# A decoder block on Trainium2: the score stage of cross attention on raw row sums with the normalising rate put in later, and the last four pairs of heads of tile 1 token-major

## The chip, the cores and the metric

One Trainium2 chip, all 8 cores. Each core runs the same program on its own batch element (256 tokens of width 128). The time is device microseconds of the slowest core. Three runs of the kernel before gave 47.19, 47.21 and 47.28 us, median 47.21.

## What is computed

```python
x = _layernorm(x + _L0_attn_ref(x, Wq, Wk, Wv, Wg, Wo, g_norm_w))   # retention, 4 heads, gated
x = _layernorm(x + _L0_xattn_ref(x, ctx_1024, w_q, w_k, w_v, w_o))  # cross attention
x = _layernorm(x + _L0_ffn_ref(x, expert_w, expert_b, gate_w, combine_w))  # 8 experts, top 2
...
q = (query @ w_q.T).reshape(B, T_q, 16, 8)
attn = jax.nn.softmax(jnp.einsum('bqhd,bkhd->bhqk', q, k) * scale, axis=-1)
out = jnp.einsum('bhqk,bkhd->bqhd', attn, v).reshape(B, T_q, 128)
return out @ w_o.T
```

`_layernorm` subtracts the mean over the width and divides by sqrt(var + eps). Cross attention has 16 heads of 8 channels over 64 context rows.

## The kernel before

The 256 tokens are two tiles of 128 (`j` = 0, 1). There is one instruction stream for each engine, written out by hand in program order; the engines meet only through semaphores (`s[...]`), each event counting up. PSUM is eight banks of 512 float32 (`bank`). Nothing is planned by a scheduler: an engine that waits holds back all that is written behind it. Nearly every matrix product goes through the helper `mm` (line 684), so rows of the trace are told apart by their operands, moving operand first. A float32 product appears as two records (two passes over the moving columns), a product of `fp32r` operands as one.

The stages. (1) Loads; retention: `ret_scores`, `decayed`, `ret_out`, squares, the rates `rms` (GpSimd, `power`, line 267), gating (`gated`, `scaled` into `og`). (2) While tile 0 is gated, TensorE folds the query weight into the masked keys (`key_bd`, 8 blocks for the 8 pairs of heads; GpSimd L287): `score_w`, 128x1024. It is split into a high and a low `fp32r` part, since `fp32r` products are the fast ones and keep fewer bits. (3) `g_T`, `ret_proj`: the retention's output projection is added to the residual `x` in `sum1_ps`; VectorE takes statistics (`stats1`, `moments`, `variance`), GpSimd the rate (`norm_rate`), VectorE `normalise` gives `x1`; it is transposed (`x1_T`) and split into high and low (`x1_r`). (4) Scores twice: token-major (`x_scores`, high parts alone) for the row maxima (`head_max`, VectorE), and key-major (`x_scores_T`, three products each for 8 pairs of heads, both tiles at once). The maxima are transposed (`max_T`), copied, and `less_max` subtracts them in PSUM by a product with the selector `pick`; then four exponentials of 128x512 (`probsT`). (5) The values: `v_bd` holds for each pair of heads the values and a column of ones, padded to 32 columns (`STRIP`); `av_strips` has `v_bd` as weights, four pairs side by side in 32-column strips of the array; the results are copied and transposed back (`av_T`), divided by the sums (`sums_inverse`, `attended`), transposed (`att_T`) and projected (`x_proj`) onto the residual. (6) The second norm in the same way, `x2_T`, high and low parts; before it the experts' biases are put into the four banks of `z` by products of ones with the split bias row (`biases`, 64 rows of `fp32r`). (7) The experts (`upper`, `lower`), top-two gating, the mix of experts over TensorE and VectorE, `combined`, the third norm and the store.

`keep_warm(to, times)` issues products of a zero tile in bf16 whose results nobody reads; 51 records of the trace are such products.

Splitting the experts' weights (`ffn_r`, 128x1032, a copy and a subtraction) is on VectorE, behind the row maxima; splitting the bias row is on GpSimd.

## Time and profile before

| | |
|---|---|
| median of 3 runs | 47.21 us (47.19 to 47.28) |
| profiled execution, its own time | 47.49 us |
| its span on the slowest core, core 0 | 45.6 us (cores 44.7 to 45.6) |
| busy | PE 38.9, PEld 28.7, DVE 26.7, ACT 19.6, POOL 16.7 us |

PE is TensorE, PEld its weight loads, DVE VectorE, ACT ScalarE, POOL GpSimd. The time of the execution is 1.89 us more than the span: that much lies around it. Times inside the trace count from the span's start on core 0. PE's busy time includes the 8.6 us of the 51 `keep_warm` records.

### The profile page before, as it was taken

The page shows a single profiled execution, that of the slowest core. Times are in us where ns is not written, and L with a number is a line of the kernel's source. Part 1 is how long each engine was busy: PE and PEld are TensorE (multiplying, and loading weights), DVE is VectorE, ACT ScalarE, POOL GpSimd, SP SyncE. Part 2 cuts the span into 40 slices and gives each one's busy share as a digit, 9 for nine tenths or more (in the row PEclk, how much of TensorE's full clock was granted, in tenths as well). Part 3 has the DMA queues.
Part 4 walks back from the last instruction along what each step waited for, and adds up shares of the span by engine and source line. Part 5 has one row for each costly group of instructions (what it writes and reads, how often), then busy time and mean ns, then how long its engine had stood idle before and what let it go on. Part 6 is the DMA issues. An engine that isn't in the chain of part 4 may idle for free.

```text
span 45.6 us, 782 instructions; the slowest of 8 cores (44.7 to 45.6 us)
## 1 busy us (share of the span) xinstructions
PE 38.9 (85%) x257; PEld 28.7 (63%) x257; DVE 26.7 (59%) x95; ACT 19.6 (43%) x45; POOL 16.7 (37%) x32
## 2 busy tenths in 40 slices
PE   0999969599999999999999999999979999895000
PEld 0768725369965978476997856765459889692000
DVE  0000496639537482997999923738745989917620
ACT  0029036310635929208984952078032999230000
POOL 4984521044176304399993000004500029100800
PEclk9999999999999999999999999999999999999855
DMA  0295798620000000000000000000000000000022
GB/s 0 47 295 105 134 235 259 264 105 8 0 0 0 0 14 0 0 7 0 0 0 0 0 0 0 0 0 14 0 0 0 0 0 0 0 0 0 0 58 58
DMA packets 1591, 1.82 MB, mean 40 GB/s; under 512 B 306, under 2 KB 1458, under 8 KB 1588
## 3 DMA queue, kind: packets, MB, share of 16 engines
q1 hardware_dynamic: 868, 1.12, 9.2%
q10 hardware_dynamic: 720, 0.66, 5.0%
q8 instruction: 2, 0.03, 0.3%
q14 instruction: 1, 0.01, 0.1%
HBM read 1.65 MB, written 0.13 MB: 39 GB/s over the span
## 4 chain that ended last, share of the span: by engine, by line
PE 61%; DMA 16%; DVE 6%; ACT 4%; issue 3%; SPq 2%; POOL 1%; POOLq 1%
PE bank L684 56%; DMA query_pack<-query_dram 16%; ACT h_sb L414 2%; DVE ln_stats L447 2%; DVE acc L660 2%; PE bank L864 2%; ACT diag L435 1%; POOL ln_rate L267 1%; POOLq L70 1%; PE bank L792 1%; PE bank L733 1%; SPq L239 1%; PE bank L868 1%; DVE y L463 1%; SPq L238 1%
## 5 line engine op out<-in xcount | busy, mean ns | idle before, releaser
L684 PE MATMUL bank<-warm 128*128 128x256 bf16 x51 | 8.6, 313 | 1.1 <-POOL warm L252 1.1
L267 POOL TENSOR_TENSOR ln_rate<-ln_var,minus_half 128x1 f32<-128x1 f32 x6 | 3.2, 545 | 13.6 <-DVE ln_var L458 13.6
L684 PEld LDWEIGHTS bank<-warm 128*128 128x128 bf16 x51 | 5.5, 113 | 2.7 <-POOL warm L252 1.1
L684 PE MATMUL bank<-ffn_r,x_r 128*128 128x512 f32 (+1 forms) x18 | 3.7, 351 | 0.3 <-ACT x_r L404 0.3
L471 DVE TENSOR_TENSOR by_cos<-bank,rope_pack 128x256 f32<-128x256 f32 x2 | 0.8, 422 | 5.2 <-PE bank L684 5.2
L447 DVE BATCH_NORM_STATS2 ln_stats<-bank 128x6 f32<-128x128 f32 x6 | 1.8, 297 | 3.0 <-PE bank L684 3.0
L684 PE MATMUL bank<-x_r,score_w 128*128 128x256 f32 x24 | 3.5, 292 | 0.0
L684 PEld LDWEIGHTS bank<-ffn_r,x_r 128*128 128x128 f32 x18 | 2.8, 189 | 0.9 <-ACT x_r L404 0.5
L684 PEld LDWEIGHTS bank<-x_r,score_w 128*128 128x128 f32 x24 | 3.2, 189 | 0.2
L317 POOL TENSOR_TENSOR diag<-ident,w_all 128x128 f32<-128x128 f32 x4 | 1.5, 415 | 4.9 <-DVE w_all L648 4.9
L267 POOL TENSOR_TENSOR rms<-ssq_eps,minus_half 128x4 f32<-128x4 f32 x2 | 2.2, 1081 | 2.3 <-DVE ssq_eps L509 2.3
L414 ACT ACTIVATE h_sb<-bank 128x512 f32<-128x512 f32 x4 | 2.4, 592 | 1.3 <-PE bank L684 1.2
L328 ACT ACT_TABLE_LOAD x1 | 1.3, 1283 | 3.2 <-issue 3.2
L394 ACT ACTIVATE probsT<-bank 128x512 f32<-128x512 f32 x4 | 2.2, 598 | 1.1 <-PE bank L684 1.1
L546 DVE TENSOR_REDUCE neg_max<-bank 128x8 f32<-128x512 f32 x4 | 2.6, 682 | 0.0
L306 POOL TENSOR_TENSOR bias_r<-bias_in,bias_r 32x1024 fp32r<-32x1024 f32 x1 | 2.4, 2377 | 0.1
L684 PE MATMUL bank<-diag,h_sb 128*128 128x128 f32 x16 | 2.3, 285 | 0.0
L684 PEld LDWEIGHTS bank<-v,ret_probs 128*128 128x128 f32 x16 | 2.0, 191 | 0.2
L684 PE MATMUL bank<-v,ret_probs 128*128 128x64 f32 x16 | 2.1, 275 | 0.0
L684 PEld LDWEIGHTS bank<-diag,h_sb 128*128 128x128 f32 x16 | 2.0, 191 | 0.1
L287 POOL TENSOR_TENSOR key_bd<-key,query_pack 128x512 f32<-128x512 f32 x1 | 1.0, 1042 | 2.7 <-ACT key L355 2.7
L660 DVE SCALAR_TENSOR_TENSOR acc<-h_sb,w_all,acc 128x128 f32<-128x128 f32 x6 | 2.0, 390 | 0.0
(129 smaller groups left out, 83.0 us busy)
## 6 DMA issues: line engine op xcount, KB each, us to landing
ffn_pack<-ffn_dram SPq DMA_DIRECT2D x1, 580.0 KB, 7.3
query_pack<-query_dram SPq DMA_DIRECT2D x1, 196.0 KB, 7.2
mid_pack<-mid_dram ACTq DMA_DIRECT2D x1, 132.0 KB, 6.9
out_w_pack<-out_w_dram ACTq DMA_DIRECT2D x1, 128.5 KB, 7.0
w_qk_pack<-w_qk_dram ACTq DMA_DIRECT2D x1, 128.0 KB, 2.9
x_pack<-x_dram SPq DMA_DIRECT2D x1, 128.0 KB, 2.7
w_v_pack<-w_v_dram ACTq DMA_DIRECT2D x1, 128.0 KB, 4.1
w_g_pack<-w_g_dram ACTq DMA_DIRECT2D x1, 128.0 KB, 7.3
```

What stands on the lines that cost most here:

```text
L267: pool.tensor_tensor(rate, var_eps, minus_half[:, 0:var_eps.shape[-1]], ALU.pow).then_inc(done, 1)
L287: pool.tensor_tensor(key_bd[:, :, :], key[:, :].unsqueeze(1).broadcast_to([D, PAIRS, XK]), half_mask.unsqueeze(2).broadcast_to([D, PAIRS, ...
L306: pool.tensor_tensor(bias_r[32:64, :], bias_in[32:64, :], bias_r[32:64, :].bitcast(F32), ALU.subtract).then_inc(s["bias_lo"], 1)
L317: pool.tensor_tensor(diag[:, j, e, :], ident, w_all[:, j, e:e + 1].broadcast_to([P, P]), ALU.mult).then_inc(s["w_diag"], 1)
L328: act.preload_act_table_set("silu_and_others")
L394: act.activation(probsT[:, 2 * m:2 * m + 2, :], bank[:, T_BANK + m, :].rearrange("p (n t) -> p n t", t=T), ACT.Exp).then_inc(s["exp"], 1)
L414: act.activation(h[:, j, 4 * m:4 * m + 4, :], bank[:, Z_BANK[j] + m, :].rearrange("p (e d) -> p e d", d=D), ACT.Silu)\
L447: dve.bn_stats(ln[k - 1]["stats"][:, j, :], tokens).then_inc(s[f"stats{k}"], 1)
L546: dve.tensor_reduce(neg_max[:, j, 8 * m:8 * m + 8], bank[:, S_BANK[j] + m, :].rearrange("p (n k) -> p n k", k=XK), AX.X, ALU.max, negate=T ...
L660: dve.scalar_tensor_tensor(acc[:, j, n, :], h[:, j, e, :], w, acc[:, j, n - 1, :], ALU.mult, ALU.add).then_inc(mixed[j], 1)
L684: return pe.matmul(o, l, r, start=start, stop=stop, **k)
L864: return pe.transpose(av_ps(j)[:, half * P:(half + 1) * P], avT[:, half, j, :], ident)
```

## The change

The score stage is taken from the first norm's input. `centre` (identity minus 1/128) and a `w_ret` whose rows have their mean removed (`w_ret_sum`, `w_ret_mean`, `w_ret_c`) make the centred sum directly, token-major (`sum1_ps`, for the variance alone) and key-major (`s1T_ps`, copied to `s1T`). The query is projected from `s1T` (`query_proj`), in float32. `key_bd` has four blocks instead of eight. Scores are products over 32 rows of the array, four groups (`rows_of(g)`) of four heads, each into a bank of its own, float32 and unsplit. Row maxima are those of the scores without the rate. The rate comes as a row broadcast to all partitions (`rate_row`, a product of the broadcast rate with the identity) and multiplies the query (`scaled_query`) and `s1T` (`scaled_x1T`, the residual for `sum2`); the maxima get it in their transposition, by a product with a diagonal of rates (`diagonal_rate`, `max_T`). Exponentials are eight of 128x256, one for each tile and group.

The values: tile 0 goes by strips and transpositions, tile 1 by strips for the first four pairs, and for the last four as token-major products with `probsT` as weights and 32 columns moving (`av_tokens`). The biases are float32 products over 128 rows of `causal` with a bias tile of one row and zeros, and stand one by one between `att_T` and `x_proj`. Splitting `ffn_w` moves to GpSimd, behind `scaled_x1T`. The 37 `keep_warm` products behind the opening become 2 and 6.

On GpSimd, from the rates `rms` (L267) to the rates of the second norm, stood before the change (`bias_in`, `bias_r`: the bias row and its split):

```order
L267 TENSOR_TENSOR rms<-ssq_eps,minus_half 128x4 x2
L267 TENSOR_TENSOR ln_rate<-ln_var,minus_half 128x1 x2
L300 TENSOR_TENSOR score_w<-score_whole_sb,score_w 128x512
L304 CAST bias_r<-bias_in 64x1024
L306 TENSOR_TENSOR bias_r<-bias_in,bias_r 32x1024
L267 TENSOR_TENSOR ln_rate<-ln_var,minus_half 128x1 x2
```

After the change, on GpSimd, from the second of the rates `rms` (L280 is `power` here):

```order
L280 TENSOR_TENSOR rms<-ssq_eps,minus_half 128x4
L280 TENSOR_TENSOR ln_rate<-ln_var,minus_half 128x1
L315 TENSOR_TENSOR rate_diag<-ident,ln_rate 128x128
L280 TENSOR_TENSOR ln_rate<-ln_var,minus_half 128x1
L321 TENSOR_TENSOR query_s<-query,rate_rows_sb 128x128
L315 TENSOR_TENSOR rate_diag<-ident,ln_rate 128x128
L321 TENSOR_TENSOR query_s<-query,rate_rows_sb 128x128
L325 TENSOR_TENSOR x1T<-s1T,rate_rows_sb 128x128 x2
L337 CAST ffn_r<-ffn_pack 128x1032
L339 TENSOR_TENSOR ffn_r<-ffn_pack,ffn_r 128x1032
```

The two splits of the bias row are gone; six products of 128x128 and the split of the experts' weights stand in their place.

On TensorE, the score stage from the second tile's `x_scores` to the values stood before as (`score_w,x_r` are token-major scores, `x_r,score_w` key-major ones, `ident,neg_max` the maxima's transposition, `maxT_sb,pick` `less_max`, `probsT,v_bd` the strips):

```order
L684 MATMUL bank<-score_w,x_r 128x512 x2
L684 MATMUL bank<-x_r,score_w 128x256 x6
L816 MATMUL bank<-ident,neg_max 16x128
L684 MATMUL bank<-x_r,score_w 128x256 x6
L816 MATMUL bank<-ident,neg_max 16x128
L684 MATMUL bank<-x_r,score_w 128x256 x6
L684 MATMUL bank<-maxT_sb,pick 128x256 x6
L684 MATMUL bank<-x_r,score_w 128x256 x6
L684 MATMUL bank<-maxT_sb,pick 128x256 x2
L684 MATMUL bank<-probsT,v_bd 32x256 x4
```

After the change, from the second rate row (`ident,ln_rate`) on (`key_bd,query` are token-major scores, `query_s,key_bd` key-major ones, `rate_diag,neg_max` the maxima):

```order
L723 MATMUL bank<-ident,ln_rate 128x128
L723 MATMUL bank<-key_bd,query 128x256 x4
L723 MATMUL bank<-query_s,key_bd 128x128 x4
L723 MATMUL bank<-rate_diag,neg_max 128x128
L723 MATMUL bank<-query_s,key_bd 128x128 x4
L723 MATMUL bank<-maxT_sb,pick 128x128 x8
L723 MATMUL bank<-query_s,key_bd 128x128 x4
L723 MATMUL bank<-rate_diag,neg_max 128x128
L723 MATMUL bank<-query_s,key_bd 128x128 x4
L723 MATMUL bank<-probsT,v_bd 32x128 x4
L723 MATMUL bank<-maxT_sb,pick 128x128 x8
L723 MATMUL bank<-probsT,v_bd 32x128 x4
```

The two tiles now follow each other: tile 0 is through `less_max` before the key-major scores of tile 1 are begun, and the first strips of tile 0 stand ahead of `less_max` of tile 1.

On TensorE from the last strips to the transposition of `x2` stood before:

```order
L684 MATMUL bank<-probsT,v_bd 32x128 x8
L864 MATMUL bank<-ident,avT_sb 128x128 x4
L684 MATMUL bank<-warm 128x256 x5
L868 MATMUL bank<-ident,att_sb 128x128
L684 MATMUL bank<-warm 128x256 x3
L868 MATMUL bank<-ident,att_sb 128x128
L684 MATMUL bank<-mid_pack,attT_sb 128x128 x2
L684 MATMUL bank<-bias_r,ones_r 128x512 x2
L684 MATMUL bank<-warm 128x256 x6
L684 MATMUL bank<-bias_r,ones_r 128x512 x2
```

After the change, from the first token-major values (`v_bd,probsT`) on:

```order
L723 MATMUL bank<-v_bd,probsT 128x32 x2
L911 MATMUL bank<-ident,avT_sb 128x128
L723 MATMUL bank<-v_bd,probsT 128x32 x2
L723 MATMUL bank<-bias_in,causal 128x512
L931 MATMUL bank<-ident,att_sb 128x128
L723 MATMUL bank<-mid_pack,attT_sb 128x128
L723 MATMUL bank<-bias_in,causal 128x512
L931 MATMUL bank<-ident,att_sb 128x128
L723 MATMUL bank<-bias_in,causal 128x512
L723 MATMUL bank<-mid_pack,attT_sb 128x128
L723 MATMUL bank<-bias_in,causal 128x512
L723 MATMUL bank<-warm 128x256 x6
```

The bias products have moved from behind both `x_proj` to between the steps that lead there.

The diff, cut to its core:

```diff
+ROWS = 32
+GROUPS, GROUP = P // ROWS, ROWS // XD
...
+            sp.dma_start(bias_in[0:1, :], a["bias"]).then_inc(s["bias_loaded"], 16)
...
+            pool.memset(neg_max[:, :, :, :], 0.0).then_inc(s["max_zeros"], 1)
...
+            pool.wait_ge(s["ident_made"], 2)
+            pool.tensor_scalar(centre[:, :], ident, 1.0 / D, None, ALU.subtract).then_inc(s["centre_made"], 1)
...
+            pool.wait_ge(s["w_ret_sums"], 1)
+            pool.tensor_scalar(w_ret_mean[:, :], w_ret_sum[:, :], 1.0 / D, None, ALU.mult).then_inc(s["w_ret_mean"], 1)
+            pool.wait_ge(s["w_ret_mean"], 1)
+            pool.tensor_tensor(w_ret_c[:, :, :], w_ret_o, w_ret_mean[:, :].unsqueeze(2).broadcast_to([P, 2, D]), ALU.subtract).then_inc(s["w_ret_centred"], 1)
...
+            power(ssq_eps[:, 0, :], rms[:, 0, :], s["rms_eps"], s["rms_rate"], 1)
+            pool.tensor_copy(pick[:, :, :], max_mask.unsqueeze(2).broadcast_to([P, GROUP, XK])).then_inc(s["pick_made"], 1)
+            power(ssq_eps[:, 1, :], rms[:, 1, :], s["rms_eps"], s["rms_rate"], 2)
...
+            def diagonal_rate(j):
+                pool.wait_ge(s["rate1"], j + 1)
+                pool.tensor_tensor(rate_diag[:, j, :], ident, ln[0]["rate"][:, j:j + 1].broadcast_to([P, P]), ALU.mult).then_inc(s["rate_diag"], 1)
...
+            def scaled_query(j):
+                pool.wait_ge(s["rate_rows_kept"], j + 1)
+                pool.wait_ge(s["query_kept"], j + 1)
+                tokens = slice(j * P, (j + 1) * P)
+                pool.tensor_tensor(query_s[:, tokens], query[:, tokens], rate_rows[:, tokens], ALU.mult).then_inc(s["query_scaled"], 1)
...
+            def scaled_x1T(j):
+                tokens = slice(j * P, (j + 1) * P)
+                pool.tensor_tensor(x1T[:, tokens], s1T[:, tokens], rate_rows[:, tokens], ALU.mult).then_inc(s["x1T_made"], 1)
...
             norm_rate(1, 0)
+            diagonal_rate(0)
             norm_rate(1, 1)
...
+            scaled_query(0)
+            diagonal_rate(1)
+            scaled_query(1)
+            scaled_x1T(0)
+            scaled_x1T(1)
...
+            pool.wait_ge(s["ffn_loaded"], 16)
+            pool.tensor_copy(ffn_r[:, 0, :], ffn_w).then_inc(s["ffn_w_hi"], 1)
+            pool.wait_ge(s["ffn_w_hi"], 1)
+            pool.tensor_tensor(ffn_r[:, 1, :], ffn_w, ffn_r[:, 0, :].bitcast(F32), ALU.subtract).then_inc(s["ffn_w_lo"], 1)
...
             gate_out(1)
+            value_out()
             g_out(0)
-            score_w_hi(1)
...
             act.preload_act_table_set("exp_and_others")
+            centred_out(1)
+            rate_rows_out(0)
+            query_out(1)
+            rate_rows_out(1)
             max_out(0)
...
+            def x_exp(j, g):
+                act.wait_ge(s["x_scoresT"], GROUPS * j + g + 1)
+                tokens = slice(j * P, (j + 1) * P)
+                act.activation(probsT[:, 2 * g:2 * g + 2, tokens], scoresT_ps(j, g), ACT.Exp)\
+                   .then_inc(s["exp"], 1)
...
+            for j in range(J):
+                for g in range(GROUPS):
+                    x_exp(j, g)
...
+            dve.wait_ge(s["w_ret_centred"], 1)
+            dve.tensor_scalar(w_ret[:, :, :], w_ret_c[:, :, :], norm_w[:, 0:1], RV ** 0.5, ALU.mult, ALU.mult).then_inc(s["out_w_scaled"], 1)
...
+                dve.wait_ge(s["x_scores"], GROUPS * (j + 1))
+                dve.wait_ge(s["max_zeros"], 1)
+                if m:
+                    dve.wait_ge(s["rate_rows_kept"], 1)
+                two = slice(2 * m, 2 * m + 2)
+                dve.tensor_reduce(neg_max[:, j, two, 0:GROUP], bank[:, S_BANK[j] + 2 * m:S_BANK[j] + 2 * m + 2, 0:GROUP * XK].rearrange("p g (n k) -> p g n k", k=XK),
                                   AX.X, ALU.max, negate=True).then_inc(s["max"], 1)
...
+            dve.wait_ge(s["centred"], 1)
+            dve.tensor_copy(s1T[:, 0:P], s1T_ps(0)).then_inc(s["centred_kept"], 1)
             stats1(0)
+            dve.wait_ge(s["query"], 1)
+            dve.tensor_copy(query[:, 0:P], query_ps(0)).then_inc(s["query_kept"], 1)
             moments(1, 0)
             variance(1, 0)
             stats1(1)
...
+            dve.wait_ge(s["maxT"], 2)
+            dve.tensor_copy(maxT[:, P:T], max_ps(1)).then_inc(s["maxT_kept"], 1)
+            def strips_out(j, half):
+                dve.wait_ge(s["av_strips"], 2 * j + half + 1)
+                dve.tensor_copy(avT[:, j, half, :], av_strips_ps(j, half)).then_inc(s["av_strips_kept"], 1)
...
-                mm(sum1_ps(j), xT[j], ident, stop=False, skip_group_check=True)
+                mm(s1T_ps(j), centre[:, :], xT[j], stop=False, skip_group_check=True)
+                mm(sum1_ps(j), xT[j], centre[:, :], stop=False, skip_group_check=True)
...
-            pe.wait_ge(s["key_masked"], 1)
-            pe.wait_ge(s["gate_kept"], 1)
-            for m in range(2):
-                half_rows = slice(RV * m, RV * m + RV)
-                mm(bank[:, SCORE_W_BANK[m], :], w_xq[half_rows, :], key_bd[half_rows, :, :].rearrange("p n k -> p (n k)"),
-                   tile_position=(RV * m, 0)).then_inc(s["score_proj"], 1)
             pe.wait_ge(s["decayed"], 2 * RH)
             g_proj(1)
+            pe.wait_ge(s["mid_loaded"], 16)
+            mm(value_ps, ctxT[:, :], w_xv).then_inc(s["value_proj"], 1)
+            pe.wait_ge(s["gate_kept"], 1)
+            pe.wait_ge(s["centre_made"], 1)
+            residual_1(0)
             pe.wait_ge(s["out_w_scaled"], 1)
             g_T(0)
-            residual_1(0)
+            pe.wait_ge(s["value_kept"], 2)
             residual_1(1)
-            pe.wait_ge(s["mid_loaded"], 16)
-            mm(value_ps, ctxT[:, :], w_xv).then_inc(s["value_proj"], 1)
+            pe.wait_ge(s["gate_kept"], 2)
+            keep_warm(0, 2)
+            ret_proj_T(0)
+            g_T(1)
             ret_proj(0)
-            pe.wait_ge(s["gate_kept"], 2)
-            keep_warm(0, 3)
-            g_T(1)
-            keep_warm(0, 4)
-            ret_proj(1)
-            keep_warm(0, 6)
...
+            def x_scores(j):
+                pe.wait_ge(s["query_kept"], j + 1)
+                for g in range(GROUPS):
+                    mm(bank[:, S_BANK[j] + g, 0:GROUP * XK], query[rows_of(g), j * P:(j + 1) * P], key_bd[rows_of(g), :, :].rearrange("p n k -> p (n k)"),
+                       tile_position=(ROWS * g, 0)).then_inc(s["x_scores"], 1)
+            def x_scores_T(j, two):
+                pe.wait_ge(s["query_scaled"], j + 1)
+                pe.wait_ge(s["max"], 2 * j + two + 1)
                 for n in range(2):
-                    o = bank[:, T_BANK + m, n * T:(n + 1) * T]
-                    last = mm(o, pick[:, 2 * m + n, :], maxT[:, :], start=False, stop=n == 1, skip_group_check=True)
-                last.then_inc(s["x_scoresT"], 1)
+                    for g in (2 * two, 2 * two + 1):
+                        mm(scoresT_ps(j, g)[:, n, :], key_bd[rows_of(g), 2 * n:2 * n + 2, :].rearrange("p n k -> p (n k)"), query_s[rows_of(g), j * P:(j + 1) * P],
+                           start=n == 0, stop=False, tile_position=(ROWS * g, 0), skip_group_check=True)
+            def less_max(j):
+                pe.wait_ge(s["maxT_kept"], j + 1)
+                for n in range(2):
+                    for g in range(GROUPS):
+                        last = mm(scoresT_ps(j, g)[:, n, :], pick[rows_of(g), 2 * n:2 * n + 2, :].rearrange("p n k -> p (n k)"),
+                                  maxT[rows_of(g), j * P:(j + 1) * P], start=False, stop=n == 1, tile_position=(ROWS * g, 0), skip_group_check=True)
+                        if n == 1:
+                            last.then_inc(s["x_scoresT"], 1)
             def max_T(j):
+                pe.wait_ge(s["rate_diag"], j + 1)
                 pe.wait_ge(s["max"], 2 * j + 2)
-                pe.transpose(max_ps(j), neg_max[:, j, :], ident).then_inc(s["maxT"], 1)
+                mm(max_ps(j), neg_max[:, j, :, :].rearrange("p g n -> p (g n)"), rate_diag[:, j, :], start=False, skip_group_check=True).then_inc(s["maxT"], 1)
...
+            query_proj(0)
+            ret_proj(1)
+            ret_proj_T(1)
+            pe.wait_ge(s["key_masked"], 1)
+            x_scores(0)
+            rate_row(0)
+            query_proj(1)
+            pe.wait_ge(s["max"], 1)
+            rate_row(1)
+            pe.wait_ge(s["stats1"], 2)
+            x_scores(1)
+            pe.wait_ge(s["rate_rows_kept"], 2)
+            x_scores_T(0, 0)
             max_T(0)
-            x_scores_T(2)
-            x_scores_T(3)
+            x_scores_T(0, 1)
+            pe.wait_ge(s["pick_made"], 1)
+            less_max(0)
+            x_scores_T(1, 0)
             max_T(1)
-            pe.wait_ge(s["score_lo2"], 1)
-            x_scores_T(4)
-            x_scores_T(5)
-            pe.wait_ge(s["pick_made"], 1)
-            pe.wait_ge(s["maxT_kept"], J)
-            less_max(0)
+            x_scores_T(1, 1)
+            def residual_2(j):
+                pe.wait_ge(s["x1T_made"], j + 1)
+                mm(sum2_ps(j), x1T[:, j * P:(j + 1) * P], ident, stop=False, skip_group_check=True)
...
+            def av_strips(j, half):
+                pe.wait_ge(s["exp"], GROUPS * j + 2 * half + 2)
+                for c in range(STRIPS):
+                    last = mm(av_strips_ps(j, half)[c * STRIP:(c + 1) * STRIP, :], v_bd[:, STRIPS * half + c, :],
+                              probsT[:, STRIPS * half + c, j * P:(j + 1) * P], start=j == 0, tile_position=(0, c * STRIP), skip_group_check=True)
...
+            def av_tokens(g):
+                pe.wait_ge(s["exp"], GROUPS + g + 1)
+                for n in (2 * g, 2 * g + 1):
+                    last = mm(av_ps(1)[:, n * STRIP:(n + 1) * STRIP], probsT[:, n, P:T], v_bd[:, n, :])
+                return last
+            pe.wait_ge(s["v_ones"], 2)
+            av_strips(0, 0)
             less_max(1)
...
+            def bias(j, m):
+                mm(bank[:, Z_BANK[j] + m, :], causal[:, :], bias_in[:, m * BANK:(m + 1) * BANK], stop=False, skip_group_check=True)
...
+            av_tokens(2)
+            av_T(1, 0)
+            av_tokens(3).then_inc(s["av"], 1)
+            bias(0, 0)
             att_T(0)
-            keep_warm(Z_BANK[1], 3)
+            x_proj(0)
+            bias(0, 1)
             att_T(1)
-            x_proj(0)
```

## Rows read from the trace of the kernel before

**Rows 1.** The page's head and its first part.

```profile
span 45.6 us, 782 instructions; the slowest of 8 cores (44.7 to 45.6 us)
PE 38.9 (85%) x257; PEld 28.7 (63%) x257; DVE 26.7 (59%) x95; ACT 19.6 (43%) x45; POOL 16.7 (37%) x32
```

**Rows 2.** The chain that ended last: start us, us, what.

```profile
1.72 7.17 DMA query_pack<-query_dram
...
30.12 2.94 PE bank L684 x14
```

**Rows 3.** Timeline, 12 to 17: start us, us, engine line op, [idle <-releaser].

```profile
13.00 1.13 PE L684 MATMUL bank<-key_bd,query_pack 64*128 64x512 f32 x4
...
14.03 1.13 POOL L267 TENSOR_TENSOR rms<-ssq_eps,minus_half 128x4 f32<-128x4 f32 x1 [0.66 <-DVE ssq_eps L509]
...
15.51 0.71 PE L684 MATMUL bank<-w_ret,ogT 128*128 128x128 f32 x4
...
15.81 0.43 DVE L519 TENSOR_TENSOR og<-u,rms 128x256 f32<-128x256 f32 x1
...
16.26 0.30 DVE L447 BATCH_NORM_STATS2 ln_stats<-bank 128x6 f32<-128x128 f32 x1
...
16.80 0.38 ACT L348 ACTIVATE ogT<-bank 128x256 f32<-128x256 f32 x1 [0.86 <-PE bank L733]
```

**Rows 4.** Timeline, 17 to 28.

```profile
17.05 0.55 POOL L267 TENSOR_TENSOR ln_rate<-ln_var,minus_half 128x1 f32<-128x1 f32 x1 [1.89 <-DVE ln_var L458]
...
20.08 0.68 DVE L546 TENSOR_REDUCE neg_max<-bank 128x8 f32<-128x512 f32 x1
...
21.58 0.88 PE L684 MATMUL bank<-x_r,score_w 128*128 128x256 f32 x6
...
26.40 0.60 ACT L394 ACTIVATE probsT<-bank 128x512 f32<-128x512 f32 x1 [0.24 <-PE bank L684]
...
27.46 0.64 PE L684 MATMUL bank<-probsT,v_bd 128*32 128x128 f32 x16
```

**Rows 5.** Timeline, 28 to 34.

```profile
28.03 0.80 PE L864 MATMUL bank<-ident,avT_sb 128*128 128x128 f32 x4
...
29.67 0.28 ACT L400 ACTIVATE attT_sb<-bank 128x128 f32<-128x128 f32 x1 [1.22 <-PE bank L868]
...
30.00 0.98 PE L684 MATMUL bank<-mid_pack,attT_sb 128*128 128x128 f32 x4
...
30.91 0.73 PE L684 MATMUL bank<-bias_r,ones_r 64*128 64x512 f32 x2
...
31.95 0.96 DVE L463 TENSOR_SCALAR x<-bank,ln_mv,ln_rate 128x128 f32<-128x128 f32 x2
...
32.99 0.44 PE L901 MATMUL bank<-ident,x 128*128 128x128 f32 x2
...
33.69 3.70 PE L684 MATMUL bank<-ffn_r,x_r 128*128 128x512 f32 x18 [0.26 <-ACT x_r L404]
```

**Rows 6.** GpSimd by line and form: count | busy us, mean ns.

```profile
L306 POOL TENSOR_TENSOR bias_r<-bias_in,bias_r 32x1024 fp32r<-32x1024 f32 x1 | 2.4, 2377 | 0.1
L317 POOL TENSOR_TENSOR diag<-ident,w_all 128x128 f32<-128x128 f32 x4 | 1.5, 415 | 4.9 <-DVE w_all L648 4.9
...
L287 POOL TENSOR_TENSOR key_bd<-key,query_pack 128x512 f32<-128x512 f32 x1 | 1.0, 1042 | 2.7 <-ACT key L355 2.7
...
L304 POOL CAST bias_r<-bias_in 64x1024 fp32r<-64x1024 f32 x1 | 1.0, 1030 | 0.1
```

**Rows 7.** Timeline, a split of the array (7.5) and a change of split (26.9).

```profile
7.51 0.50 PE L684 MATMUL bank<-rotT_sb 32*128 32x128 f32 x8
...
26.86 0.52 PEld L684 LDWEIGHTS bank<-ident_r,x_r 128*128 128x128 f32 x4 [0.41 <-issue]
```

**Rows 8.** Stretches: busy us of each engine, granted clock, DMA share, GB/s.

```profile
20.00:24.00 4.00, 3.96 (x31) 3.38 (x30) 3.77 (x7) 3.00 (x5) 3.86 (x3) 1.00 0.00 0
...
42.00:45.60 3.60, 0.00 (x0) 0.00 (x0) 1.17 (x6) 0.00 (x0) 1.04 (x2) 0.64 0.13 36
```

254 lines of the change are left out of this document (95 added, 159 removed).

## The prediction

> **What bounds the kernel now.** I read the page first [rows 1]: in a span of 45.6 us TensorE is busy for 38.9, VectorE for 26.7. That says little by itself, since 8.6 us of TensorE's time are filler. The chain of waits [rows 2] says more: a load until 8.9, and from there TensorE nearly without a break; up to the first expert product (33.69) the only links of other engines are short copies, statistics and a rate. So I looked at the timeline stage by stage [rows 3 to 5] and asked which dependence ends last in each. Five events carry the sum: the first output projection of the retention at 15.51 [rows 3], the first key-major score at 21.58, the end of the last exponential at 26.40 + 0.60 = 27.00 [rows 4], the end of the last `av_T` at 28.03 + 0.80 = 28.83, the end of the second `x_proj` at 30.00 + 0.98 = 30.98, and the first expert product at 33.69 [rows 5]. Behind 33.69 the change leaves the order of every engine as it was, so what is gained or lost by then is the result.
>
> **The change part by part.** Unit prices first. A float32 product over 128 columns has two passes; alone it takes 0.98 / 2 = 0.49 [rows 5], in a stream (0.71 - 0.28) / 4 = 0.11 a pass [rows 3, 5]. Four float32 products in the four row groups of the array took 0.50 together [rows 7], so the groups do run side by side. After a change of how the array is split, the next product starts about 0.2 behind the last pass instead of 0.11: weights are not loaded ahead there (0.41 idle of the weight loads before 26.86 [rows 7]). ScalarE copies 128x128 in 0.28 and 128x256 in 0.38 [rows 3, 5], VectorE reads 128x128 in about 0.30 [rows 3]; a hop between engines adds about 0.05.
>
> *To 15.3.* The float32 product of 13.00 (1.13 us) and ScalarE's copies of its result fall away, so the gate of tile 1 comes about 1 us earlier. In its place `w_ret_c` (128x256 on GpSimd, 0.415 + 128 x 1.63 ns = 0.62, the slope from 0.415 for 128 and 1.042 for 512 columns [rows 6]) stands ahead of `rms` of tile 0, and the 0.35 us of `pick` (by 1.03 for 1024 columns [rows 6]) ahead of `rms` of tile 1, where GpSimd had 0.66 us idle [rows 3]. I cost both at nothing; if that idle time is gone they delay `og` of tile 1, which has room: `og` comes at 15.16 (end of `rms`) + 0.5 instead of 15.81 + 0.43. The first projection, now key-major, starts at 15.3 instead of 15.51. The extra float32 products of the centred residual fill TensorE's time while it waits for `og`.
>
> *To the first key-major score: from 21.58 to 20.33.* `ret_proj_T(0)` 0.71, ends 16.0. `g_T(1)` and `ret_proj(0)` behind it are six passes, the last ends at 16.7. Statistics 0.30, query copy 0.29: 17.34. From statistics to GpSimd's start it was 17.05 - 16.56 = 0.49 [rows 3, 4]: 17.83. On GpSimd `norm_rate` 0.55 [rows 4], `diagonal_rate` 0.42 [rows 6], `norm_rate` 0.55: 19.4. `rate_row(1)` 0.49, copy 0.28, hops: 20.3. Hidden beside this: ScalarE's table load, the scores of tile 0 (four groups of 256 columns, about 0.65, over by 18.5), its maxima (twice 0.68 [rows 4], 20.0), `scaled_query(0)` (19.9). What is removed is the normalise, transpose, split of `x1` with its four hops, and the maxima of tile 0 no longer stand between. I take -1.25.
>
> *To the last exponential: from 27.00 to 25.8.* First `x_scores_T` 0.65 with the change of split, `max_T` 0.49, copy 0.36, the next `x_scores_T` meanwhile, `less_max(0)` from 21.95, first exponential at 22.4. Then TensorE is what ends last for tile 1: from 21.95 `less_max` 0.23, `x_scores_T` 0.55, `max_T` 0.4, `x_scores_T` 0.65, four strips 0.3, `less_max` with its end 0.4 make 24.5, and four exponentials of 128x256 at 0.31 to 0.38 each make 25.8 (26.0 at the dear end). The stretch is as long as before (5.5 against 5.4 us): the saved key-major work (24 products of 256 columns) is given back in changes of split and in going tile by tile.
>
> *To the end of the values: from 28.83 to 27.2.* When the last exponential ends only `av_tokens(3)` is left. TensorE: end of the strips of tile 1 at 25.95, then 4 + 1 + 4 passes of 0.11 and a tail of 0.28. An `av_tokens` pass moves 32 columns, but loads 128; the trace has no such row, its bounds are 0.05 and 0.2 a pass (0.4 less, 0.7 more); I take the 0.11 at which loads of 128 columns are paced. This leg: 1.4 instead of 1.83.
>
> *To the second `x_proj`: from 30.98 to 31.1.* Here the gain goes. Before, two `fp32r` bias products of 512 columns took 0.73 together [rows 5] and stood behind `x_proj`. A float32 pair of 512 columns took 1.13 for two half arrays at once [rows 3]; less the tail it is 0.85 to 0.95 a product, whatever the rows. From 27.05: bias 0.85, `att_T`, copy and hops 0.65, `x_proj` 0.33, bias 0.87, `att_T` 0.11, bias 0.86, `x_proj` 0.38 with its tail: 31.1. The leg is 3.9 instead of 2.15, so +1.75. Three biases are on the path; at 0.95 each it is 0.3 more.
>
> *To the experts: 2.7 becomes 2.05.* Before, statistics, rates and normalising of tile 1 queued behind tile 0 and `x2_T` behind the last biases (it started at 32.99, `x2` of tile 0 was there at 32.35). Now tile 0 is done two microseconds earlier, and tile 1 runs alone: 0.79 from statistics to the rate's start, 0.55, 0.05, 0.41 [rows 3 to 5] give 32.95, and the experts start at 33.15. The last bias and the six fillers end at 32.5, before that.
>
> Sum: 15.3 + 5.03 + 5.47 + 1.4 + 3.9 + 2.05 = 33.15, against 33.69: -0.54. I take -0.5: the span 45.1, the profiled execution 47.0 against its 47.49, and, as the median is 0.28 under that execution, **46.7 us** against 47.21.
>
> *GpSimd's new last work.* `ffn_r` is split behind `scaled_x1T(1)`, which ends at 21.6: the copy 1.03, the subtraction of 1032 columns 0.42 + 904 x 1.63 ns = 1.9 or, by the row that ran beside VectorE's own copy, 2.4 [rows 6]: 24.6 to 25.1, and 25.9 if the copy is slowed as well. TensorE waits for it ahead of `av_tokens(2)` at 25.95, with the whole value stage behind. I cost it at nothing; each 0.1 later than that costs 0.1.
> The row of 2.4 us was beside a VectorE copy within SBUF. The Trainium skill (GPSIMD Engine Reference, Specifications) says that GpSimd's way to SBUF is shared with VectorE, with contention when VectorE reads two SBUF inputs or runs in a two-port mode. VectorE reads PSUM throughout 21.6 to 25, so by that rule the low end holds; by the row alone it may be the high one.
>
> **The rivals.**
> *Slower by changes of split.* Between 20.3 and 27.2 TensorE changes the split of the array on the path eight times (row groups, whole, column strips). For: the weight loads stand idle at such a place [rows 7], before there were few of them. Against: the row shows 0.1 extra, which is in the sum. If each costs 0.1 more, and the exponentials 0.38, the score and value legs grow by 1.0: 47.7; it decides from 0.07 more on each.
> The Trainium skill (TensorEngine Tiling (Array Packing), Key Properties) says that changing the tiling mode drains TensorE, while changing only the tile does not. It speaks against this change; a whole drain is the tail of 0.17 of a pass, eight of them 1.3 instead of my 0.8, which would make 47.2 of it.
> *The clock falls.* It was granted at 1.00 all through TensorE's work, filler included, and 0.64 on the mean only behind 42, with nothing on TensorE [rows 8]. 3.96 of 4 us were busy in the score stage; with the fillers gone I count about two thirds there. At 1.2 GHz instead of 2.4 over a stretch of the score stage the passes double: about 1.5 us, 48.3 after the gain, more if the biases fall into it. Against: no pause is over half a microsecond.
> *GpSimd late.* `ffn_w_lo` at 26.5 instead of 25.1: 47.2, no change.
> *More than forecast.* Changes of split at nothing extra (0.8 less over the two legs, half of it covered by ScalarE) and short `av_tokens`: 46.1.
>
> **How the numbers follow.** From no change this measurement tells about 0.2%, 0.1 us. Forecast (46.3 to 47.0) 0.50; more 0.12; changes of split, slower 0.18; clock 0.12; GpSimd 0.08. Range 46.1 to 47.8: it takes in all but the clock's and the ends of the first two. Faster: 0.47 of the forecast and the 0.12, 0.59; same: 0.03 and 0.06 of GpSimd, 0.09; slower 0.32.
>
> **What would show it.** Key-major scores from 20.3, the last exponential over at 25.8, the last value at 27.2, four bias products of 0.85 with `x_proj` ending at 31.1, experts at 33.15, no wait of TensorE on GpSimd's `ffn_r`, the clock at 1.00 to the end of TensorE's work. Wrong it is if the eight changes of split make the exponentials end after 26.4, if a stretch stands at 1.2 GHz, or if TensorE stands before `av_tokens(2)`.

## The result and the profile after

Thirty runs of the changed kernel gave a median of 46.98 us, thirty of the kernel before beside them 47.28. The ratio is 0.993, with a 95% interval of 0.9913 to 0.9948: about 0.33 us faster. Some executions of any kernel on all eight cores take some per cent longer than the rest; medians and the limits in brackets are over all runs of a kernel, while ratios leave those executions out. The forecast was 46.7, in a range of 46.1 to 47.8, with faster as the likelier side. The sign is right; the gain is some two thirds of the 0.5 that I forecast.

The head of the page of the changed kernel, against [rows 1]:

```profile
span 46.0 us, 847 instructions; the slowest of 8 cores (44.5 to 46.0 us)
PE 39.2 (85%) x283; PEld 28.9 (63%) x283; DVE 23.4 (51%) x93; ACT 17.4 (38%) x45; POOL 19.3 (42%) x41
```

The slowest core of this one execution (core 6, 46.0 us) was late before the changed stretch began: its second `rms` ended at 16.01, the median core's at 14.70. Among the other cores it varies from 14.47 to 15.20. This is spread of the loading at the start: from TensorE's first gate product (`w_g_pack`) to the end of the second `rms` it is 4.00 us on all cores of both kernels, within 0.01. So the spans of two single executions say little here, and I count from the end of the second `rms` instead. Counted so, all eight cores of one execution agree within 0.03 us. All rows below are of core 0 of the changed kernel (span 44.7), where the second `rms` ends at 14.50.

The five legs of the prediction, medians over the eight cores, in us. The first events are the same as in the prediction. For the end of the values I take the start of tile 1's reciprocal, which waits for them:

```
leg                                  before   forecast   after
second rms -> first key-major score   6.43      5.17      5.20
-> last exponential ends              5.41      5.47      5.45
-> values (start of reciprocal)       2.16    (below)     1.59
-> second x_proj ends                 1.81    (below)     3.92
-> first expert product               2.71      2.05      1.99
sum                                  18.52     17.99     18.16
```

By TensorE's own end of the last value, as the prediction had it, core 0 gives 26.19 + 0.53 = 26.72, which is 1.55 behind the last exponential where 1.4 was forecast, and 30.67 - 26.72 = 3.95 where 3.9 was. From the first expert product to TensorE's last work it is 7.95 before and 7.94 after: nothing changed there. So the traces give -0.36 us, and the timed runs about -0.33.

The score stage, timeline of core 0 from the gating to the first key-major scores (start us, us, engine line op), against [rows 3, 4]:

```profile
13.38 1.12 POOL L280 TENSOR_TENSOR rms<-ssq_eps,minus_half 128x4 f32<-128x4 f32 x1 [0.17 <-DVE ssq_eps L547]
...
14.69 0.68 PE L723 MATMUL bank<-ogT,w_ret 128*128 128x128 f32 x4
...
16.96 0.55 POOL L280 TENSOR_TENSOR ln_rate<-ln_var,minus_half 128x1 f32<-128x1 f32 x1 [2.45 <-DVE ln_var L496]
...
17.94 0.56 POOL L280 TENSOR_TENSOR ln_rate<-ln_var,minus_half 128x1 f32<-128x1 f32 x1
...
18.76 0.49 PE L723 MATMUL bank<-ident,ln_rate 128*128 128x128 f32 x2 [0.25 <-DVE neg_max L590]
...
19.18 0.71 PE L723 MATMUL bank<-key_bd,query 32*128 32x256 f32 x8
...
19.71 0.61 PE L723 MATMUL bank<-query_s,key_bd 32*128 32x128 f32 x8
```

The rates are there at 17.94 + 0.56 = 18.50, which is 4.00 behind `rms`; I had 4.24. A quarter of a microsecond came earlier than forecast and went again at the next step, since `rate_row(1)` is written behind a wait for the first row maxima: it starts at 18.76, 4.25 behind `rms`, and the row names VectorE's `neg_max`, whose first half ends at 4.20. A later run, `e11_best`, bears this out: there the rates come at 4.08 instead of 4.00, and `rate_row(1)` still starts at 4.25.

From 20 to 27, where tile follows tile (same view, against [rows 4]):

```profile
20.86 1.04 POOL L337 CAST ffn_r<-ffn_pack 128x1032 fp32r<-128x1032 f32 x1
...
21.20 0.45 PE L723 MATMUL bank<-maxT_sb,pick 32*128 32x128 f32 x8
...
21.65 1.21 ACT L419 ACTIVATE probsT<-bank 128x256 f32<-128x256 f32 x4 [0.59 <-PE bank L723]
21.98 2.38 POOL L339 TENSOR_TENSOR ffn_r<-ffn_pack,ffn_r 128x1032 fp32r<-128x1032 f32 x1
...
23.48 0.30 PEld L723 LDWEIGHTS bank<-maxT_sb,pick 32*128 32x128 f32 x8 [0.20 <-issue]
...
23.95 1.21 ACT L419 ACTIVATE probsT<-bank 128x256 f32<-128x256 f32 x4 [1.10 <-PE bank L723]
...
25.18 0.43 PE L723 MATMUL bank<-probsT,v_bd 128*32 128x128 f32 x8
...
25.54 0.63 PE L723 MATMUL bank<-v_bd,probsT 128*128 128x32 f32 x4
25.67 0.29 DVE L612 COPY avT_sb<-bank 128x128 f32<-128x128 f32 x1 [0.35 <-PE bank L723]
...
26.02 0.33 PE L911 MATMUL bank<-ident,avT_sb 128*128 128x128 f32 x1
...
26.19 0.53 PE L723 MATMUL bank<-v_bd,probsT 128*128 128x32 f32 x4
```

The last exponential ends at 23.95 + 1.21 = 25.16. At a change of split the weight loads stand idle for 0.20, as at 23.48. The subtraction of `ffn_r` takes 2.38 us and ends at 24.36; TensorE asks for it at 25.53, when its strips are through. It is hidden.

From the values to the experts, against [rows 5]:

```profile
26.55 1.10 PE L723 MATMUL bank<-bias_in,causal 128*128 128x512 f32 x2
...
27.50 0.27 PE L931 MATMUL bank<-ident,att_sb 128*128 128x128 f32 x1
...
28.46 1.02 PE L723 MATMUL bank<-bias_in,causal 128*128 128x512 f32 x2
...
29.32 0.27 PE L931 MATMUL bank<-ident,att_sb 128*128 128x128 f32 x1
...
29.43 1.02 PE L723 MATMUL bank<-bias_in,causal 128*128 128x512 f32 x2
...
30.29 0.38 PE L723 MATMUL bank<-mid_pack,attT_sb 128*128 128x128 f32 x2
...
32.67 1.29 PE L723 MATMUL bank<-ffn_r,x_r 128*128 128x512 f32 x6
```

A row of two records here is one float32 product. From its start to the start of what follows it takes 0.86 (28.46 to 29.32, 29.43 to 30.29), and the first one 0.95 (26.55 to 27.50).

The stretches of core 0, against [rows 8]; the column behind POOL is the granted clock:

```profile
20.00:24.00 4.00, 4.00 (x64) 3.13 (x64) 1.87 (x4) 1.53 (x6) 3.92 (x5) 1.00 0.00 2
...
28.00:32.00 4.00, 3.87 (x17) 2.23 (x18) 1.58 (x9) 1.64 (x3) 1.04 (x2) 1.00 0.00 0
...
40.00:44.70 4.70, 0.61 (x4) 0.30 (x2) 1.89 (x10) 0.07 (x1) 1.04 (x2) 0.75 0.09 28
```

TensorE kept the full clock to the end of its work, with 22 filler records instead of 51. I had counted two thirds busy in the score stage; the row says 4.00 of 4.

### The profile page after: what moved, and what is told of

Its sections match the earlier page's. It is cut to its first block, busy times and chain, and to the rows that moved or that the text cites. A ratio compares the mean times of both kernels' runs of the same rounds, so it can differ in the third digit from the quotient of the medians.

```text
span 46.0 us, 847 instructions; the slowest of 8 cores (44.5 to 46.0 us)
## 1 busy us (share of the span) xinstructions
PE 39.2 (85%) x283; PEld 28.9 (63%) x283; DVE 23.4 (51%) x93; ACT 17.4 (38%) x45; POOL 19.3 (42%) x41
## 4 chain that ended last, share of the span: by engine, by line
PE 60%; DVE 9%; DMA 8%; issue 7%; ACT 5%; POOL 4%; POOLq 1%
PE bank L723 54%; DMA w_qk_pack<-w_qk_dram 8%; POOL ln_rate L280 4%; ACT h_sb L452 2%; DVE ln_stats L485 2%; PE bank L747 2%; DVE acc L699 2%; PE bank L911 2%; DVE neg_max L590 2%; ACT diag L473 1%; PE bank L773 1%; POOLq L72 1%; DVE og L557 1%; DVE x L501 1%; DVE y L501 1%
## 5 line engine op out<-in xcount | busy, mean ns | idle before, releaser
L280 POOL TENSOR_TENSOR ln_rate<-ln_var,minus_half 128x1 f32<-128x1 f32 x6 | 3.2, 545 | 12.3 <-DVE ln_var L496 12.3
L723 PE MATMUL bank<-warm 128*128 128x256 bf16 x22 | 4.4, 366 | 1.1 <-POOL warm L263 1.1
L723 PEld LDWEIGHTS bank<-warm 128*128 128x128 bf16 x22 | 2.7, 129 | 2.4 <-POOL warm L263 1.1
L723 PE MATMUL bank<-bias_in,causal 128*128 128x512 f32 x8 | 4.1, 604 | 0.0
L419 ACT ACTIVATE probsT<-bank 128x256 f32<-128x256 f32 x8 | 2.4, 388 | 1.7 <-PE bank L723 1.7
L723 PE MATMUL bank<-query_s,key_bd 32*128 32x128 f32 x32 | 2.7, 286 | 0.0
L723 PE MATMUL bank<-w_qk_pack,x_pack 128*128 128x256 f32 x4 | 2.0, 667 | 0.6 <-DMA w_qk_pack<-w_qk_dram 0.6
L339 POOL TENSOR_TENSOR ffn_r<-ffn_pack,ffn_r 128x1032 fp32r<-128x1032 f32 x1 | 2.4, 2387 | 0.1
L723 PEld LDWEIGHTS bank<-query_s,key_bd 32*128 32x128 f32 x32 | 2.1, 185 | 0.4
L364 ACT ACTIVATE v<-bank 128x256 f32<-128x256 f32 x2 | 0.8, 384 | 3.9 <-PE bank L723 3.9
L280 POOL TENSOR_TENSOR rms<-ssq_eps,minus_half 128x4 f32<-128x4 f32 x2 | 2.2, 1086 | 0.2 <-DVE ssq_eps L547 0.2
L528 DVE TENSOR_TENSOR ret_probs<-bank,decay 128x256 f32<-128x256 f32 x4 | 1.5, 420 | 1.4 <-PE bank L723 1.2
```

The costliest lines, as they stand in the source:

```text
L280: pool.tensor_tensor(rate, var_eps, minus_half[:, 0:var_eps.shape[-1]], ALU.pow).then_inc(done, 1)
L339: pool.tensor_tensor(ffn_r[:, 1, :], ffn_w, ffn_r[:, 0, :].bitcast(F32), ALU.subtract).then_inc(s["ffn_w_lo"], 1)
L419: act.activation(probsT[:, 2 * g:2 * g + 2, tokens], scoresT_ps(j, g), ACT.Exp)\
L528: dve.tensor_tensor(probs[:, n:n + heads, j, :], bank[:, SCORE_BANK + n:SCORE_BANK + n + heads, 0:P], decay[:, n:n + heads, :], ALU.mult). ...
L723: return pe.matmul(o, l, r, start=start, stop=stop, **k)
```

## The experiments

Twelve kernels were measured. Two of the expectations below were written for forms that have no time; each is followed by the form that has one. Times are medians beside runs of the kernel before on the same chip (47.3 to 47.4); legs are read as above, and "total" is from the second `rms` to the first expert product (18.16 in the changed kernel).

**The float32 biases, moved behind.** `e2_bias_behind`:

```diff
-            bias(0, 0)
             att_T(0)
             x_proj(0)
-            bias(0, 1)
             att_T(1)
-            bias(1, 0)
             x_proj(1)
-            bias(1, 1)
-            keep_warm(AV[1], 6)
+            bias(0, 0)
+            bias(0, 1)
+            bias(1, 0)
             x2_T(0)
             x2_T(1)
+            bias(1, 1)
```

> The changed kernel with the four float32 bias products moved behind both x_proj, three ahead of the transpositions of x2 and one behind them; the last six fillers are gone. Theory (TensorE's occupancy ahead of x_proj is the cost, not the work as such): x_proj of tile 1 ends 1.9 earlier, at 1.4 + 0.6 us behind the values instead of 3.95; then three products of 0.85 hold x2_T, so the experts start 0.5 earlier, not 1.9. Rival (place does not matter, 3.4 us of TensorE are there either way): within 0.1 of the changed kernel.

Measured: 47.21 us (46.21 to 47.59). The leg to `x_proj` fell from 3.92 to 1.92, the next grew from 1.99 to 3.09, the total is 17.26 on five cores. That is 0.9 less. But on three cores it is 18.96 (four of the five runs had at least one such core; the fifth, with none, took 46.21). The stretches of core 3, one of those three:

```profile
26.00:28.00 2.00, 1.27 (x8) 0.84 (x8) 1.12 (x6) 0.80 (x3) 0.00 (x0) 1.00 0.00 0
28.00:30.00 2.00, 2.00 (x5) 0.97 (x5) 1.31 (x7) 1.04 (x1) 1.08 (x2) 0.53 0.00 0
30.00:32.00 2.00, 2.00 (x5) 0.73 (x4) 0.11 (x1) 0.00 (x0) 0.00 (x0) 0.62 0.00 0
```

and of core 0, one of the five:

```profile
28.00:30.00 2.00, 1.63 (x6) 0.90 (x6) 1.54 (x9) 1.56 (x2) 0.82 (x2) 1.00 0.00 0
30.00:32.00 2.00, 2.00 (x9) 0.98 (x7) 0.49 (x2) 0.39 (x2) 0.26 (x1) 1.00 0.00 0
```

TensorE on core 3 was busy for 1.27 of 2 us between 26 and 28. Then it was granted half the clock (1.2 GHz) for 3.41 us, by the trace's record of the clock, just when the biases streamed. Its longest idle stretches there were two of 0.37 each. The six fillers that this edit drops are not the reason: they would stand behind `x_proj(1)`, and the clock fell at 28.12, before that had ended (28.30). My reading is that taking the biases off the path uncovered a thin stretch that they had filled; the next run tests it.

**The same, filled.** `e6_behind_filled` adds `keep_warm(Z_BANK[1], 5)` behind `att_T(0)` and `keep_warm(Z_BANK[1], 4)` behind `att_T(1)`.

> The kernel with the biases behind both x_proj, and nine fillers in the two gaps that this leaves in TensorE's work. Without fillers three of eight cores fell to a granted 0.5 for 3.4 us there and started the experts 1.7 later than the other five. Theory (the thin stretch let the clock fall): clock 1.00 on every core, experts 17.26 after the second rms on all eight, time 0.9 us under the changed kernel. Rival (the fall comes from the dense float32 products): as without fillers, two or three cores at 18.96.

Measured: 46.48 us (46.42 to 51.19), ratio 0.9813 (0.9771 to 0.9856). Total 17.26 to 17.28 on all eight cores, clock at 1.00 to the end of TensorE's work. Nine fillers in TensorE's idle time cost nothing there and kept the clock: no core of the six runs has a mean granted clock under 0.974, where four of the five runs without fillers have one of 0.959 to 0.963.

**The biases in `fp32r`, in their new places.** GpSimd splits the bias row again, 64 rows, and the product reads `ones_r` and `bias_r`. The expectation was first written for a form that has no time:

> The changed kernel with its bias products as fp32r again (64 rows, high and low part), in the same places of TensorE's order; the copy for the high part is on GpSimd behind k_tok, the subtraction behind the second rate rms, both where GpSimd stood idle. Theory (the float32 biases between the steps to x_proj take back what the score stage gains): three products on the path cost 0.85 each and would cost about 0.25 or vanish in waits, so the second x_proj ends 1.4 earlier, and from the end of the second rms to the first expert product it is 16.8 instead of 18.16 us; time about 1.3 us under the changed kernel. Rival (copies and hops pace that leg anyway): 0.3 at most. Second rival: the subtraction of 2.4 us ends later than norm_rate can start, and the score stage is 0.3 late.

There two instructions of GpSimd touched the same rows with nothing between them. `e1b_bias_fp32r` orders them:

```diff
+            pool.wait_ge(s["bias_hi"], 1)
+            pool.wait_ge(s["rms_rate"], J)
+            pool.tensor_tensor(bias_r[32:64, :], bias_in[32:64, :], bias_r[32:64, :].bitcast(F32), ALU.subtract).then_inc(s["bias_lo"], 1)
+            pool.wait_ge(s["bias_lo"], 1)
             norm_rate(1, 0)
...
-                mm(bank[:, Z_BANK[j] + m, :], causal[:, :], bias_in[:, m * BANK:(m + 1) * BANK], stop=False, skip_group_check=True)
+                mm(bank[:, Z_BANK[j] + m, :], ones_r[:, :], bias_r[:, m * BANK:(m + 1) * BANK], stop=False, skip_group_check=True)
```

> The changed kernel with its bias products as fp32r again (64 rows, high and low part), in the same places of TensorE's order; GpSimd makes the high part behind k_tok and the low part between the second rate rms and the first norm_rate, where it stood idle, with waits for its own earlier results there. Theory (the float32 biases between the steps to x_proj take back what the score stage gains): a product costs about 0.25 instead of 0.85, the second x_proj ends 1.4 earlier, and from the end of the second rms to the first expert product it is 16.8 instead of 18.16 us. Rival (copies and hops pace that leg anyway): 0.3 at most. Second rival: the subtraction of 2.4 us ends behind the point where norm_rate could start (2.45 after the rate), and the score stage is up to 0.3 late.

Measured: 50.01 us, ratio 1.0485 (1.0407 to 1.0563). On cores that kept the clock the total is 17.38, so 0.78 less than the changed kernel (legs 5.35, 5.45, 1.59, 3.04, 1.95). I had expected 1.36 less. GpSimd's subtraction makes the first key-major score 0.15 late, and the biases are not as cheap as I had them. Core 5, which kept the clock:

```profile
27.99 0.49 PE L734 MATMUL bank<-bias_r,ones_r 64*128 64x512 f32 x1
...
28.41 0.33 PE L942 MATMUL bank<-ident,att_sb 128*128 128x128 f32 x1
```

A bias between two float32 products takes 28.41 - 27.99 = 0.42, where I had put 0.25; two stand so on the path, and the third lies in the wait for ScalarE's copy ahead of `x_proj(1)`. Its 64 rows are one more change of split on either side, which is the likely reason; no run separates it.

On three cores the clock stood at a half for 10.24 us, and on a fourth for 3.41 (the next expectation counts five cores; it was four). Core 3:

```profile
26.00:28.00 2.00, 1.63 (x11) 1.15 (x10) 0.68 (x3) 0.28 (x1) 0.00 (x0) 1.00 0.00 0
28.00:32.00 4.00, 4.00 (x12) 2.04 (x12) 1.59 (x10) 1.56 (x2) 1.08 (x2) 0.55 0.00 0
32.00:36.00 4.00, 3.85 (x16) 3.03 (x14) 1.45 (x8) 0.88 (x3) 0.00 (x0) 0.50 0.00 0
36.00:40.00 4.00, 4.00 (x16) 3.26 (x16) 2.84 (x18) 2.32 (x8) 1.47 (x4) 0.67 0.00 0
```

Is that the clock after thin work, or do `fp32r` products bring it by themselves? `e9_fp32r_filled` adds four fillers behind each `att_T`, and has twelve instead of six at the end.

> The kernel with biases in fp32r in the places of the changed kernel, which had 50.0 us with the clock down to a half on five cores, with fillers added: four behind each transposition of the attended values and twelve at the end. Theory (the clock, not the fp32r products, made it 50.0): the clock stays at 1.00 on all eight cores, the experts start 17.35 to 17.5 behind the rates everywhere, 46.2 us (46.98 - 0.78). Rival (fp32r products of 64 rows are themselves slow or draw the throttle): still cores with a granted clock of 0.5 and a time of 48 or more.

Measured: 47.53 us (47.22 to 47.97), ratio 1.0047 (1.0009 to 1.0086). The clock stayed at 1.00 through TensorE's work on all eight cores, so `fp32r` products alone do not bring the fall. But the total is 18.16 to 18.20, not 17.4: the leg to `x_proj` grew from 3.04 to 3.47 and the next from 1.95 to 2.32. The fillers cost 0.8, as much as `fp32r` had saved. Four of them, behind `att_T(0)`, stand in the wait for ScalarE's copy and cost next to nothing (first bias to `x_proj(0)` 1.13 on core 0, against 1.11). The four behind `att_T(1)` have a bias behind them and cost 0.43, and twelve instead of six at the end cost 0.37. My 46.2 for it was wrong.

**The score and value stages.** `e3_less_max_first` moves one line:

```diff
+            less_max(1)
             av_strips(0, 0)
-            less_max(1)
             av_strips(0, 1)
```

> The changed kernel with less_max of tile 1 ahead of the first strips of tile 0, so two changes of the array's split fewer between 22.9 and 24.2. Theory (changes of split are on the path): the last exponential ends 0.35 earlier and the experts start 0.2 earlier. Rival (the value stage is paced by the strips' copies and TensorE's sum of work): exponentials 0.35 earlier, experts within 0.1.

Measured: 46.91 us (46.64 to 48.03), ratio 0.9892 (0.9853 to 0.9931). The last exponential comes 0.48 earlier, the experts 0.13 (total 18.03), since the value leg grows from 1.59 to 1.95. TensorE there (timeline of core 0):

```profile
23.16 0.64 PE L723 MATMUL bank<-probsT,v_bd 128*32 128x128 f32 x16
...
24.00 0.33 PE L911 MATMUL bank<-ident,avT_sb 128*128 128x128 f32 x1 [0.20 <-DVE avT_sb L612]
...
24.82 0.43 PE L723 MATMUL bank<-probsT,v_bd 128*32 128x128 f32 x8
```

The exponentials were over at 23.23 + 1.21 = 24.44, and tile 1's strips start at 24.82. What ends last is TensorE's work on tile 0: strips, transpositions and residual.

`e8_all_strips` undoes the token-major half and nothing else (TensorE's part; VectorE gets the copy of the second strips, `strips_out(1, 1)`):

```diff
-            av_tokens(2)
+            av_strips(1, 1)
             av_T(1, 0)
-            av_tokens(3).then_inc(s["av"], 1)
+            av_T(1, 1).then_inc(s["av"], 1)
```

> The token-major half is undone and nothing else: the last four pairs of heads of tile 1 go by column strips, a copy on VectorE and a transposition, as the first four do. My theory of the missing 0.15 us in the value leg is that the leg is set by the copy of the first half's strips (25.67 to 25.96 on core 0 of the changed kernel), not by the token-major products. By it the undo costs little: strips 0.42 behind the first half's, copy 0.29, transposition 0.33 with hops, so tile 1's reciprocal starts 1.65 to 1.75 behind the last exponential instead of 1.59, and the experts 18.2 to 18.3 behind the rates of retention instead of 18.16: 47.0 to 47.15 against 46.98. The rival, that loading 128 columns of weights for 32 moving ones makes the token-major form dear, wants the undo to be faster: a leg of 1.4 or less, 46.8.

Measured: 46.81 us (46.53 to 46.94), ratio 0.987 (0.9816 to 0.9925). The value leg is 1.44 instead of 1.59, the next 3.84 instead of 3.92, the total 17.93. So my theory lost and its rival won: the token-major half costs 0.23 us. Core 0 of this kernel shows where:

```profile
25.09 0.64 PE L725 MATMUL bank<-probsT,v_bd 128*32 128x128 f32 x16
25.58 0.51 DVE L613 COPY avT_sb<-bank 128x128 f32<-128x128 f32 x2 [0.35 <-PE bank L725]
...
25.93 0.54 PE L913 MATMUL bank<-ident,avT_sb 128*128 128x128 f32 x2 [0.20 <-DVE avT_sb L613]
```

Sixteen strip records take 0.64, eight take 0.43, so a further group is 0.21. A group of four token-major records takes 0.53 to 0.63, and comes with a change of split. The strips' copy and transposition, which the change saves, lie beside the other half's.

**The fillers.** `e4_no_filler` removes `keep_warm(0, 2)` and `keep_warm(AV[1], 6)`.

> The changed kernel without its eight fillers behind the opening. Theory: they hold nothing; granted clock 1.00 to the end of TensorE's work, legs within 0.05, time within 0.1 us. Rival (they keep the clock): a stretch at 1.2 GHz in one core at least, and the slowest core 1 us or more later.

Measured: 47.11 us (46.79 to 48.64), ratio 0.9952 (0.9923 to 0.998); legs 5.27, 5.45, 1.59, 3.92, 1.95, total 18.17 to 18.18, clock 1.00 through TensorE's work on all eight cores. The changed kernel needs neither filler: the first leg is 0.07 longer without them, the last 0.04 shorter. By `e2_bias_behind` its thin stretch is filled by its own float32 biases.

**GpSimd's new last work.** The subtraction is done twice. Again the expectation came first for a form that has no time:

> The changed kernel with GpSimd's subtraction for the low part of the experts' weights done twice in a row, the same result. Theory (0.9 to 1.2 us of slack before av_tokens(2), behind that each 0.1 costs 0.1): the second subtraction ends 2.4 us later, 1.2 behind the slack, so the experts start 1.2 later, at 19.35 after the second rms. Rival (TensorE's wait there is hidden by what it waits for next): 0.

There the second wrote over the first with no wait between. `e5b_ffn_twice` has the wait:

```diff
+            pool.tensor_tensor(ffn_r[:, 1, :], ffn_w, ffn_r[:, 0, :].bitcast(F32), ALU.subtract).then_inc(s["ffn_w_mid"], 1)
+            pool.wait_ge(s["ffn_w_mid"], 1)
```

> The subtraction of the experts' weights on GpSimd is done twice, one behind the other. In the changed kernel it ends at 24.36 on core 0 and TensorE asks for it at 25.53, so there should be 1.17 us of room. The second takes 2.38 and ends at 26.8: TensorE stands from 25.53 to 26.8, the experts come 1.2 to 1.3 later (19.35 to 19.45 behind the rates), 48.2 us, more if the clock falls in the pause. If the path did not run through that wait, or the split were wanted only by the experts (32.67), nothing would move: 46.98.

Measured: 51.39 us (49.39 to 51.58). The total is 19.62 on four cores, 1.46 more. GpSimd on core 0, and then TensorE where it stands:

```profile
22.51 2.38 POOL L339 TENSOR_TENSOR ffn_r<-ffn_pack,ffn_r 128x1032 fp32r<-128x1032 f32 x1
24.97 2.36 POOL L341 TENSOR_TENSOR ffn_r<-ffn_pack,ffn_r 128x1032 fp32r<-128x1032 f32 x1
```

```profile
27.58 0.27 PE L725 MATMUL bank<-v_bd,probsT 128*128 128x32 f32 x1 [1.46 <-POOL ffn_r L341]
```

One subtraction more is 24.97 - 22.51 = 2.46 on GpSimd, and it cost 1.46: 1.0 us of room was there. The path does run through that wait once GpSimd is that late. On the other four cores the half clock followed the pause, for 3.41 us, and the total is 21.0.

**Put together.** `e7_both` has the `fp32r` biases in pairs behind each `att_T`, `less_max(1)` first, and twelve fillers behind `x_proj(1)`.

> The version that the runs point to: fp32r biases as in the kernel with GpSimd's split early, placed two by two in the waits ahead of x_proj, less_max of tile 1 ahead of the strips of tile 0, and 12 fillers behind the second x_proj. Theory: last exponential 0.45 earlier as alone, values 0.15 earlier, the second x_proj 2.1 earlier than in the changed kernel, the experts 16.3 after the second rms, the time 45.1 us. Rival (the second norm's chain of VectorE and GpSimd, two tiles in a row, becomes the bound): the experts at 16.8, as with the fp32r biases alone.

Measured: 46.03 us (45.57 to 46.95), ratio 0.9685 (0.9635 to 0.9734); legs 5.35, 4.97, 1.95, 2.37, 1.95, total 16.6 on all cores, 0.3 more than I expected. `e10_both_spread` spreads the biases:

```diff
             att_T(0)
             bias(0, 0)
-            bias(0, 1)
+            keep_warm(Z_BANK[1], 2)
             x_proj(0)
             att_T(1)
+            bias(0, 1)
+            keep_warm(Z_BANK[1], 2)
+            x_proj(1)
             bias(1, 0)
             bias(1, 1)
-            x_proj(1)
-            keep_warm(AV[1], 12)
+            keep_warm(AV[1], 7)
```

> The quickest so far (46.03 us; fp32r biases, tile 1's less_max ahead of the first strips, fillers at the end) with its biases spread: one behind each transposition of the attended values, with two fillers, and two behind the second x_proj with seven fillers. There x_proj waited 0.2 for the second bias. The leg from the values to the second x_proj should fall from 2.37 to 1.95 to 2.05, the experts leg stay at 1.95: 16.2 to 16.3 behind the rates instead of 16.6, 45.7 us. If the biases behind the second x_proj delay the transposition of x2, the experts leg grows instead and it stays at 16.6; if the clock falls on a core, it is 47 or more.

Measured: 45.51 us (45.12 to 47.46), ratio 0.9584 (0.953 to 0.9638); the leg to `x_proj` 2.17, still above the 1.95 to 2.05 that I expected, total 16.44.

`e11_best` adds strips for all of tile 1, `residual_2(1)` between its two strip groups, and GpSimd's bias subtraction behind the products for the scores.

> The quickest so far (45.51 us) with what the runs taught put together: all of tile 1's values by strips (no token-major half); the transposed residual of tile 1 between its two strip groups instead of ahead of both, so that the first group starts before the last exponential ends; on GpSimd the subtraction for the bias row behind the products for the key-major scores instead of ahead of the rates, and TensorE's wait for the experts' split ahead of the transposition of x2 (the subtraction then ends near 27, wanted at 31). Legs behind the rates: 5.20 (was 5.35), 4.97, 1.55 to 1.65 (was 1.95), 2.15, 2.0: the experts at 15.9 to 16.0 instead of 16.44, 45.0 us. If the token-major half was not what cost the 0.15, or VectorE's copies bound the values here, the leg stays at 1.8 and it is 45.3; if GpSimd's late work reaches the bias products, the leg behind it grows; if the clock falls on a core it is 46 or more.

Measured: 45.56 us (45.31 to 46.08), ratio 0.9643 (0.9598 to 0.9689): no better. The first leg fell to 5.20 as expected, but the value leg grew to 2.13, and the total is 16.53. Core 0:

```profile
24.69 0.43 PE L737 MATMUL bank<-probsT,v_bd 128*32 128x128 f32 x8
...
25.04 0.49 PE L737 MATMUL bank<-ident,x1T 128*128 128x128 f32 x2
...
25.46 0.43 PE L737 MATMUL bank<-probsT,v_bd 128*32 128x128 f32 x8
```

Two float32 passes between the strips put 0.42 between their starts, where the same two in a stream take 0.22: two more changes of split. `e12_residual_late` moves `residual_2(1)` behind `bias(0, 0)`, in place of the two fillers.

> One edit on the kernel before it in this list (45.56 us), whose value leg grew to 2.13 instead of falling to 1.6. There the transposed residual stood between the two strip groups of tile 1 (strips 24.69, residual 25.04, second strips 25.46 on core 0), so the array changed its split twice more and the second strips ended 0.55 after the residual was begun. Now both strip groups follow each other, and the residual stands behind the first transposition of the attended values in place of two fillers. If changes of split are the price: strips over at 25.3, tile 1's reciprocal 1.5 to 1.6 behind the last exponential, the leg behind it 2.2 to 2.3, the experts 15.95 to 16.1 behind the rates instead of 16.53, 45.0 to 45.1 us. If VectorE's serial copies set it instead, the value leg stays above 1.9 and the time at 45.4 or more.

Measured: 45.23 us (44.99 to 45.69), ratio 0.9543 (0.9496 to 0.9589). The value leg is 1.58, the total 16.06 to 16.08 on all cores, 0.46 less. This is the quickest kernel of the study, 4.6% under the one before. In it tile 1's strips stand together (core 3):

```profile
24.41 0.64 PE L737 MATMUL bank<-probsT,v_bd 128*32 128x128 f32 x16
...
24.90 0.51 DVE L625 COPY avT_sb<-bank 128x128 f32<-128x128 f32 x2
...
25.25 0.55 PE L925 MATMUL bank<-ident,avT_sb 128*128 128x128 f32 x2 [0.20 <-DVE avT_sb L625]
```

## Why the prediction was right, and where its sum was off

*To the first key-major score.* 5.17 forecast, 5.20 measured. The parts were less exact than the leg, so the closeness is in part luck: the rates came 0.24 early, and `rate_row(1)` gave that back behind its wait for the maxima, which my chain left out. The new work of GpSimd ahead of `rms`, costed at nothing, did cost nothing: the 4.00 us up to there are the same in both kernels.

*To the last exponential.* 5.47 forecast, 5.45 measured, by parts that made up for each other. From the first key-major score to `less_max(0)` it took 21.20 - 19.71 = 1.49 where 1.62 was forecast; from there to tile 1's exponentials 23.95 - 21.20 = 2.75 where 2.55 was; the exponentials 1.21 where 1.3 was. So the passes of tile 1 with their changes of split were 0.20 dearer than in my sum, and that the leg came out is luck. The price of one change, about 0.1 more than a pass, is borne out where a run isolates it, in `e11_best`.

*The values.* This term was mis-sized: 1.4 forecast, 1.55 measured. I had tile 1's strips over at 0.15 behind the last exponential, so that 9 passes were left. They are over 0.37 behind it, because TensorE is at work on tile 0 until 25.18. The nine passes with their tail then took 1.18 and not 1.27. `e3_less_max_first` confirms that it is TensorE's queue: exponentials 0.48 earlier bring 0.13. `e8_all_strips` shows in addition that the form which I took as a saving costs 0.23 against strips.

*To the second `x_proj`.* 3.9 forecast, 3.95 measured. Three of the four products are 0.86 apart as forecast; the first took 0.95. That the float32 biases eat the gain was the main point of the prediction. It is shown by `e2_bias_behind` and `e6_behind_filled` (0.9 less) and, on cores that kept the clock, by `e1b_bias_fp32r` (0.78 less).

*To the experts.* 2.05 forecast, 1.99 measured. `e4_no_filler` has 1.95, so 0.04 of it are the six fillers.

Sum: +0.03, -0.02, +0.15, +0.05, -0.06 make 0.15 of the 0.18 by which -0.36 falls short of -0.54. The rest is that the prediction's legs were those of core 0, read from rows to 0.02 or so.

*The rivals.* Slower by changes of split did not happen. The Trainium skill (TensorEngine Tiling (Array Packing), Key Properties) says that a change of tiling mode drains TensorE; the trace agrees with a wait, 0.20 of idle weight loads at 23.48, and `e11_best` shows two more of them at 0.2 together. That much was in my sum already, so it did not decide. GpSimd late did not happen: 1.0 us of room. Its subtraction took 2.38, the dear end, though VectorE was busy for only 0.6 us of it, with copies out of PSUM. By what the Trainium skill (GPSIMD Engine Reference, Specifications) says of the shared way to SBUF the cheap end of 1.9 would have held; the measurement decides, and contention with VectorE is not what makes this form dear. Rows of the changed kernel point elsewhere: my slope of 1.63 ns a column came from two products with one operand broadcast, while those with two full operands take 0.45 at 128 columns (`query_s`) and 2.38 at 1032, which is 2.1 ns a column. No run changes the form alone. The clock did not fall in the changed kernel. My reason against it, that no pause is over half a microsecond, does not hold: with the biases off the path and no idle stretch over 0.37 us ahead of it, the clock fell on three of eight cores.

## What to carry to other kernels

Count legs from the last event ahead of the changed code, on every core, and not spans: here that turned a spread of a microsecond and a half into agreement within 0.03 us. When work that is dense and slow is taken off TensorE's path, look at how full the stretch is without it, and put fillers only where TensorE waits anyway: nine of them kept the clock and took the median from 47.21 to 46.48 with every leg as it was, while in another order fourteen more cost 0.8 of the path. Keep products of one split of the array together; where a float32 product of another split stood between two groups of strips, moving it 1.6 us later, in place of two fillers, was worth 0.46 us of the legs.

## What the runs showed of the hardware that I had not expected

- The stretches at half clock were 3.41 us long in `e2_bias_behind` and `e5b_ffn_twice`, but 10.24 us on three cores of `e1b_bias_fp32r`, although TensorE was busy for 4.00 and 3.85 of 4 us meanwhile. The clock of the same program falls on some cores of an execution and not on others.
- GpSimd's subtraction into `fp32r` of 128x1032 takes 2.36 to 2.38 us, as much as the same on 32x1024 before [rows 6]. VectorE was busy for 0.6 us beside the one of the changed kernel and for 1.0 us beside the second one of `e5b_ffn_twice`, with no difference to speak of.
- In `e5b_ffn_twice` TensorE's wait for GpSimd ended 0.25 behind GpSimd's end (24.97 + 2.36 = 27.33, against 27.58), on all eight cores; behind the rates in `e1b_bias_fp32r` it was 0.15, and most hops between the other engines here are 0.02 to 0.09.
